# Cross-attention keys made in the first scan period and kept in HBM; rows and bias of a block requested ahead of its weights

**Profiler page.** One profiled execution on the slowest core, in us unless ns is written; L12 is line 12 of the kernel. 1 busy time (PEld: TensorE's weight loads), 2 busy tenths in 40 slices (PEclk: granted clock), 3 DMA queues, 4 the chain that ended last, 5 costly groups with the idle time before them and its releaser, 6 DMA issues. The chain is left out here.

```text
span 2165.9 us, 42625 instructions
## 1 busy us (share of the span) xinstructions
PE 1742.5 (80%) x12948; PEld 1089.2 (50%) x12973; DVE 1501.1 (69%) x4130; ACT 943.6 (44%) x3076; POOL 362.2 (17%) x301
## 2 busy tenths in 40 slices
PE   6667888978878876856668988879999999747876
PEld 2113444444444444633346665546666666636665
DVE  5997999699879974358848787826666666513555
ACT  3443455345425531227746565525444455312220
POOL 0661355045405530000000000000000000020101
PEclk8889999999999996557869899989999999959998
DMA  5220121112112211019000000000000000032220
GB/s 179 68 68 22 50 58 49 42 49 58 40 32 49 58 30 69 0 64 233 5 0 2 1 0 0 1 6 6 6 6 5 5 5 0 1 88 83 84 85 8
DMA packets 54940, 87.35 MB, mean 40 GB/s; under 512 B 16127, under 2 KB 32896, under 8 KB 52161
## 3 DMA queue, kind: packets, MB, share of 16 engines
q1 hardware_dynamic: 53024, 82.02, 13.8%
q0 software_dynamic: 1824, 4.21, 0.6%
HBM read 70.44 MB, written 14.46 MB: 39 GB/s over the span
## 5 line engine op out<-in xcount | busy, mean ns | idle before, releaser
L1703 POOL TENSOR_TENSOR scan_out<-scan_out,bc 128x512 f32<-128x512 f32 x256 | 324.2, 1267 | 469.1 <-DVE gs L1165 377.5
L1826 PE MATMUL ybank<-scan_out,ident 128*128 128x512 f32 x512 | 307.7, 686 | 106.8 <-POOL scan_out L1703 106.2
L1205 DVE TENSOR_TENSOR_SCAN scan_out<-gbank,dbx 128x512 f32<-128x512 f32 x256 | 313.2, 1223 | 12.9 <-ACT gbank L697 1.8
L1800 PE MATMUL cbank<-gs,a_part 128*128 128x8 f16 x5120 | 175.0, 167 | 30.5 <-DVE gs L1197 22.6
L1826 PEld LDWEIGHTS ybank<-scan_out,ident 128*128 128x128 f32 x512 | 80.7, 197 | 226.5 <-POOL scan_out L1703 226.4
L697 ACT ACTIVATE gbank<-ee,a_coef 128x504 f32<-128x504 f32 x256 | 174.8, 683 | 6.9 <-issue 6.8
L1169 DVE TENSOR_TENSOR dbx<-um,bc 128x504 f32<-128x504 f32 x256 | 175.9, 687 | 0.1
L1722 POOL DMA_INDIRECT xs_dram<-x_row,pos_u x16 | 15.7, 980 | 950.9 <-DVEq L1640 946.3
L1800 PEld LDWEIGHTS cbank<-gs,a_part 128*128 128x128 bf16 x5120 | 153.4, 98 | 38.7 <-DVE gs L1197 32.9
L712 ACT ACTIVATE s_cur<-cbank 128x16 f32<-128x16 f32 x256 | 47.1, 184 | 243.3 <-PE cbank L1800 243.3
L1793 PEld LDWEIGHTS cbank<-pparts,identb 128*128 128x128 bf16 x768 | 61.1, 103 | 140.3 <-issue 127.4
(11 more groups left out here) (288 smaller groups left out, 3538.6 us busy)
## 6 DMA issues: line engine op xcount, KB each, us to landing
bc<-bcd SPq DMA_DIRECT2D x64, 512.0 KB, 4.8
w<-in_w SPq DMA_DIRECT2D x11, 1024.0 KB, 5.0
xs_dram<-no_row SPq DMA_DIRECT2D x1, 8995.0 KB, 61.4
m_xs<-xs_dram SPq DMA_DIRECT2D x11, 257.0 KB, 5.2
xTc<-in_xT SPq DMA_DIRECT2D x4, 512.0 KB, 4.6
ctxT<-in_ctxT SPq DMA_DIRECT2D x1, 2048.0 KB, 13.7
xtk<-in_x_tok SPq DMA_DIRECT2D x4, 512.0 KB, 9.6
x_row<-x2c SPq DMA_DIRECT2D x32, 64.0 KB, 2.1
```

The lines of the kernel that those rows point to most:

```text
L1205: dve.tensor_tensor_scan(hh[:, u % 2].rearrange("p b t -> p (b t)"), gbank[u % 2][:, :], dbx[:, u % 2].rearrange("p b t -> p (b t)"), 0.0, ...
L1703: pool.tensor_tensor(hc[:, u % 2, :], hh[:, u % 2].rearrange("p b t -> p (b t)"), bc[:, u // 4, 1, :], ALU.mult).then_inc(hc_ready, 1)
L1800: ins = pe.matmul(cbank[u % 2][:, m * B:(m + 1) * B], a_parts[a][:, k, m * P:(m + 1) * P], gs2[:, g, k * B:(k + 1) * B], start=False, stop ...
L1826: pe.matmul(ybank[u % 4][:, :], ident[:, :], hc[:, u % 2, :], start=False, stop=True, skip_group_check=True).then_inc(hc_used, 1)
```

**Timings so far.**

- runs, median (lowest to highest): 2166.85 us (2165.59 to 2167.57), 3 runs
- profiled execution: 2167.83 us
- its span in the trace: 2165.9 us
- TensorE busy / weight loads: 1742.5 us (80%) / 1089.2 us (50%)
- VectorE, ScalarE, GpSimd busy: 1501.1 (69%), 943.6 (44%), 362.2 us (17%)
- DMA: 87.35 MB, mean 40 GB/s

**Task.**

```python
x = norm(x + selective_scan_block(x))        # 16 states per channel, 512 channels
x = norm(x + gated_recurrent_cell(x, ctx))   # one tanh state per time step
x = norm(x + quantised_ffn(x))
x = norm(x + causal_attention(x))            # 16 heads of 16
x = norm(x + cross_attention(x, ctx))        # 16 heads of 64, below
x = norm(x + routed_ffn(x))                  # 4 experts, below

def cross_attention(x, context):
    xn = layernorm(x) * gamma + beta
    q = (xn @ w_q).reshape(B, SQ, 16, 64)
    k, v = split(context @ w_kv, 2)          # 1024 columns each
    attn = softmax((q * 64 ** -0.5) @ k.T)
    return ((attn @ v) @ w_out + b_out) * tanh(gate)

def routed_ffn(x):
    e = argmax(x @ W_router)                 # one expert per token
    y = gelu(x @ W1[e] + b1[e]) @ Wo + bo + x
    return layernorm(y)
```

**Modification.** The keys leave cross-attention. The first half of the key and value weights is loaded at the start into the unused tile `x_row`. In the first period, step j of TensorE's loop gets one of two matmuls of a 128 x 512 piece of the keys (32 pieces, 64 steps); ScalarE copies a piece out every second step into one of four staging buffers, also in `x_row`, and waits, from the fifth piece on, until the store of the piece four before is done; SP stores each piece into a buffer in HBM (`kT_dram`). SP's stores stand behind the row loads, four per round. In this period the loops of SP, ScalarE and TensorE are written out. In cross-attention the keys of a batch are loaded from HBM into one of two buffers, as soon as the buffer's last scores are done; the tables of projections are rearranged. `context_sum` also waits for the last key product. In the last stage the rows and the bias of block i are requested ahead of the wait for the weight buffer, and the bias has a buffer for each block.

The core of the diff:

```diff
@@ -178,6 +178,9 @@
         half_m = sb("half_m", [P, 2])
         x_row = sb("x_row", [P, 16, D + 1])
         x_tok = x_row[:, :, 0:D]
+        spare = x_row[:, :, :].rearrange("p a d -> p (a d)")
+        wk_front = spare[:, 0:KD * XI].rearrange("p (k n) -> p k n", k=KD)
+        k_stage = spare[:, KD * XI:KD * XI + 4 * 512].rearrange("p (a c) -> p a c", a=4)
 
         ones = sb("ones", [P, P])
         prio = sb("prio", [P, 2, NE])
...
@@ -508,10 +518,10 @@
                            {1: [("out", -1, 7)], 2: [("q", 1, 7)], 3: [("ge", 1, 7)]}, ((0, 0, 6), (4, 1, 7))),
             [("out", B - 1, 7)]))
 
-        X_MID = {0: ("k", 0), 1: ("k", 2), 2: ("k", 3), 3: ("q", 0), 4: ("q", 2), 5: ("v", 0), 6: ("v", 2)}
-        X_LATE = {0: ("k", 1), 2: "xt", 3: ("q", 1), 4: ("q", 3), 5: ("v", 1), 6: ("v", 3)}
+        X_MID = {1: ("v", 1), 2: ("v", 2), 3: ("q", 0), 4: ("q", 2), 5: ("v", 3)}
+        X_LATE = {0: ("v", 0), 2: "xt", 3: ("q", 1), 4: ("q", 3)}
         plan_x = Plan(b_full, b_free, plan_a.end, staged(
-            [(key, 0, 7) for key in [("k", m) for m in range(4)] + ["xt"] + [("q", m) for m in range(4)]
+            [(key, 0, 7) for key in ["xt"] + [("q", m) for m in range(4)]
              + [("v", m) for m in range(4)]] + first_scores,
             attention_uses({p: [(key, 1, 7)] for p, key in X_MID.items()},
                            {**{p: [(key, 1, 7)] for p, key in X_LATE.items()}, 1: [("out", -1, 7)]},
...
@@ -539,6 +549,7 @@
                              (rows[:, :, :].rearrange("p a b -> p (a b)"), dr["rows"].broadcast_to([P, len(ROWS) * D]))):
                 sp.dma_start(dst, src).then_inc(in_w2, 16)
             sp.dma_start(ctxT[:, :, :], dr["ctxT"]).then_inc(in_ctx, 16)
+            sp.dma_start(wk_front[:, :, :], dr["w_xkv"][:, :, 0:XI]).then_inc(in_wk, 16)
             sp.dma_start(xtk[:, 0], dr["x_tok"][0]).then_inc(in_xtk[0], 16)
 
             def move_x2(c):
...
@@ -580,8 +591,25 @@
 
                     load_rows(0)
                 if s >= 2:
+                    if s == 2:
+                        for j in range(4):
+                            sp.wait_ge(k_stored[j], 16 * 8)
                     move_x2(s - 2)
-                if s < NCH:
+                if s == 0:
+                    def store_keys(g):
+
+                        m, c = g // 4, g % 4
+                        sp.wait_ge(k_copied, g + 1)
+                        sp.dma_start(kT_dram[2 * c:2 * c + 2, :, m, :].rearrange("b p c -> p b c"),
+                                     k_stage[:, g % 4, :].rearrange("p (b c) -> p b c", b=2)).then_inc(k_stored[g % 4], 16)
+
+                    for i in range(1, NS // 2):
+                        load_rows(i)
+                        for g in range(4 * (i - 1), 4 * i):
+                            store_keys(g)
+                    for g in range(4 * (NS // 2 - 1), 4 * (NS // 2)):
+                        store_keys(g)
+                elif s < NCH:
                     with sp.Fori(1, NS // 2) as i:
                         load_rows(i)
 
...
@@ -604,31 +633,42 @@
             sp.dma_start(blank, no_row[:, :].rearrange("p (o d) -> p o d", o=1).broadcast_to([P, NROWS // P, D + 1])).then_inc(filled, 16)
             ctx_b = dr["ctxT"].rearrange("p k (b c) -> p b k c", b=B)
             sp.dma_start(cT[:, :, :], ctx_b[:, 0]).then_inc(x_ctx, 16)
-
-            def next_context(b):
+            for j in range(2):
+                sp.dma_start(x_kT[:, j], kT_dram[j]).then_inc(x_k[j], 16)
+
+            def next_context(b, keys=True):
+                if keys:
+                    plan_x.wait_full(sp, ("s", NH - 1), b.near(-1))
+                    sp.dma_start(x_kT[:, 1 - b.slot], kT_dram[bass.ds(b.near(1).index, 1)].rearrange("o p m c -> (o p) m c"))\
+                      .then_inc(x_k[1 - b.slot], 16)
                 plan_x.wait_full(sp, ("v", 3), b)
                 nxt = b.near(1).index
                 sp.dma_start(cT[:, :, :], ctx_b[:, bass.ds(nxt, 1)].rearrange("p o k c -> p (o k) c")).then_inc(x_ctx, 16)
 
-            next_context(Batch(0))
+            next_context(Batch(0), keys=False)
             with sp.Fori(0, B // 2 - 1) as j:
                 next_context(Batch(1, j, True))
                 next_context(Batch(2, j, True))
             w, blocks = m_b, xs_dram.rearrange("(q h p) d -> q p h d", h=2, p=P)
             sp.wait_ge(m_tab, 1)
+            expert, block_at = {}, {}
+
+            def load_weights(i):
+                sp.dma_start(w_1[:, KD * (i % 2):KD * (i % 2) + KD, :], dr["w_1"][:, bass.ds(expert[i] * KD, KD), :]).then_inc(m_w1[i % 2], 16)
+
             for i in range(NBLK):
+                expert[i] = sp.value_load(blk_tab[0:1, 0, i:i + 1], min_val=0, max_val=NE - 1)
+                block_at[i] = sp.value_load(blk_tab[0:1, 1, i:i + 1], min_val=0, max_val=NROWS // S - 1)
+                if i == 0:
+                    load_weights(0)
+                    sp.wait_ge(m_sent, 16 * NTILE)
+                sp.dma_start(w["xs"][:, i], blocks[bass.ds(block_at[i], 1)].rearrange("o p h d -> (o p) h d")).then_inc(m_x[i], 16)
+                sp.dma_start(w["b1"][:, i, :], dr["b_1"][bass.ds(expert[i], 1), :].rearrange("o (m p) -> p (o m)", p=P),
+                             allow_slow_non_contiguous=True).then_inc(m_b1[i], 16)
                 if i >= 2:
                     sp.wait_ge(m_hid, 4 * (i - 1))
-                expert = sp.value_load(blk_tab[0:1, 0, i:i + 1], min_val=0, max_val=NE - 1)
-                block_at = sp.value_load(blk_tab[0:1, 1, i:i + 1], min_val=0, max_val=NROWS // S - 1)
-                sp.dma_start(w_1[:, KD * (i % 2):KD * (i % 2) + KD, :], dr["w_1"][:, bass.ds(expert * KD, KD), :]).then_inc(m_w1[i % 2], 16)
-                if i == 0:
-                    sp.wait_ge(m_sent, 16 * NTILE)
-                sp.dma_start(w["xs"][:, i], blocks[bass.ds(block_at, 1)].rearrange("o p h d -> (o p) h d")).then_inc(m_x[i], 16)
-                if i >= 3:
-                    sp.wait_ge(m_gel, 4 * (i - 2))
-                sp.dma_start(w["b1"][:, i % 3, :], dr["b_1"][bass.ds(expert, 1), :].rearrange("o (m p) -> p (o m)", p=P),
-                             allow_slow_non_contiguous=True).then_inc(m_b1[i % 3], 16)
+                if i >= 1:
+                    load_weights(i)
 
 
         @block.scalar
...
@@ -717,6 +757,15 @@
                             act.wait_ge(scans, 64 * s + j + 3)
                             act.activation(hstate[:, bass.ds(j, 1), :], hh[:, u % 2, :, TC - 1:TC].rearrange("p b o -> p o b"),
                                            ACT.Copy).then_inc(h_saved, 1)
+                        if s == 0 and u % 2 == 0 and j:
+                            keys_out(j // 2 - 1)
+
+                def keys_out(g):
+
+                    act.wait_ge(k_full, g + 1)
+                    if g >= 4:
+                        act.wait_ge(k_stored[g % 4], 16 * (g // 4))
+                    act.activation(k_stage[:, g % 4, :], cbank[g % 2][:, :], ACT.Copy).then_inc(k_copied, 1)
 
                 if s > 1:
                     act.wait_ge(x2_ready, s - 1)
...
@@ -728,9 +777,15 @@
                         own.did(act.activation(abar(j)[:, :, 0:1], ident[:, 0:B].rearrange("p (b o) -> p b o", o=1), ACT.Copy, scale=0.0))
                     own.wait()
                     decay_of(0, 0)
-                with act.Fori(0, NS // 2 - 1) as i:
-                    steps(i, False)
+                if s == 0:
+                    for i in range(NS // 2 - 1):
+                        steps(i, False)
+                else:
+                    with act.Fori(0, NS // 2 - 1) as i:
+                        steps(i, False)
                 steps(NS // 2 - 1, True)
+                if s == 0:
+                    keys_out(TC // 2 - 1)
                 if s < NCH:
                     nxt = s + 1 < NCH
                     act.preload_act_table_set("natural_log_exp_and_others")
...
@@ -984,16 +1033,12 @@
                     if key and not last:
                         if key == "xt":
                             normalised(nxt, "xt", "gam", "bet", x_xnT)
-                        elif key[0] == "k":
-                            x_keys(nxt, key[1])
                         elif key[0] == "q":
                             x_queries(nxt, key[1])
 
                 attention(b, last, beside)
 
             inverse_root("x0", b0)
-            for m in range(4):
-                x_keys(b0, m)
             normalised(b0, "xt", "gam", "bet", x_xnT)
             for m in range(4):
                 x_queries(b0, m)
...
@@ -1136,6 +1181,7 @@
             def context_sum():
 
                 dve.wait_ge(in_ctx, 16)
+                dve.wait_ge(k_full, TC // 2)
                 link(dve.tensor_tensor(kv[:, :, :], ctxT[:, :, :], ctxT[:, :, :], ALU.mult))
                 for k in range(KD):
                     for b in range(B):
...
@@ -1826,9 +1872,25 @@
                     pe.matmul(ybank[u % 4][:, :], ident[:, :], hc[:, u % 2, :], start=False, stop=True,
```

(63 more changed lines are left out.)

4 lines of the change are left out of this document (removed).

**Predicted.** Cross-attention and the last stage were taken as bound by TensorE, the first scan period by VectorE. Gains of 45, 7 and 44 us less 16 make 80 us off 2167.83, and runs 1 us lower: 2086, range 2068 to 2104.

**Effect.** The kernel now needs 3.6% less time.

The changed kernel takes 2088.23 us (median of 4 runs, 2086.81 to 2089.61) against 2166.22 us of the kernel before, measured beside it (4 runs). The ratio is 0.964 (95% interval 0.9623 to 0.9656). The forecast was 2086, in a range of 2068 to 2104. The profiled execution has a span of 2085.0 us, 80.9 less than before.

The account below looks back on a forecast made before the run.

Parts of the forecast that it names:

- Loop: Cross-attention loop: key groups' 7.4 us go, 1.5 becomes a wait, 0.5 gained; 6.4 us times 7 batches, 45 us.
- Rival (c): Cross-attention loop: VectorE takes over where a pair has no projection beside it; gain 4 us a batch, total 2103; chance 0.10.
- Ahead of the loop: First batch's keys before the cross-attention loop: 10.8 us gained, 3.6 given back for two slow groups; 7 us, bounds 5 to 10.
- Last stage: Rows and bias one block ahead: turns of 14.3 us instead of 19.27, 44 us gained, bounds 33 to 47.
- Rival (d): Last stage: weights become the wait in the rows' place, 30 of 44 us stay; total 2116; chance 0.05.
- First period: Keys made in the first scan period: 13 us for late stores, 2.5 cold start, 0.5 end; 16 us lost, bounds 3 to 27.
- The term that rested on an untraced store: First period: key copy waits for a store behind a row load; VectorE 1.9 us late seven times, 13 us lost.
- rival (a): First period: stores land in time, ScalarE never waits, only 3 us lost; total 2073; chance 0.17.
- The cold start: First period: TensorE about 5 us at half speed, half swallowed by buffers; 2.5 us lost.
- The end: First period: one last key product ahead of the last accumulation adds 0.5 us.
- (b): First period: clock stays as it is, some 19 of 64 steps at half speed, about 14 us more; total 2100; chance 0.12.
- (e): First period: TensorE stays at 1.2 GHz throughout, 64 steps cost 116 us against 96 gained; total 2187; chance 0.04.

Follow-up runs that it names:

- experiment 4: Changed kernel with the wait for the block before last moved back in front of rows and bias, which stay ahead of the weights; 2083.69 us.
- experiment 3: Changed kernel with SP's key stores put between the first period's row loads, in the order their data come ready; 2074.45 us, ratio 0.9555 to the kernel before.
- experiment 5: Changed kernel run once more, unaltered, for a second trace; 2087.54 us, ratio 0.9631 to the kernel before.
- experiments 6 and 7: On experiment 3's kernel: a value product ahead of pair 0's transposes, 2070.06 us; the next batch's norm one pair later, 2069.97 us.

**Why the prediction was right, and where it was not.**

The forecast's main mechanisms held in each of the three parts: keys out of TensorE's way, rows no longer waited for, stalls behind late stores. That the total lies some 2 us from the measured one is partly luck, as errors of 2 to 4.5 us in single terms cancelled.

- **Loop.** The key groups' 7.4 us went as said; the new wait was 1.06 us, where 1.5 were taken, so 6.85 us a batch came out instead of 6.4. The prediction's own rows give the smaller wait: 1561.15 + 0.6 - 1557.49 is 4.3 us, not 4.5, and 1.1 more than TensorE's 3.1. The first batch gained 9.0, 1.6 of it because its first key group had run slow before (1456.46 to 1459.89, 3.43 us instead of 1.83). TensorE waits for neither keys nor context in the loop, so the reloads cost nothing, as taken. Rival (c), VectorE takes over, is refuted by the 48.57 us spacing.
- **Ahead of the loop.** 4.8 us, below the bounds of 5 to 10. The 10.8 us in front of the transposes of normed rows came (10.7), and that groups run slow behind an idle stretch was read rightly off a row of before. But three groups ran slow, where two were taken, and the transposes took 1.11 us instead of 0.63, so 5.9 us were given back instead of 3.6. In the second trace of the same kernel two groups run slow, and the stretch gains 6.6 us (1426.63 to 1463.93).
- **Last stage.** 14.25 us a turn where 14.3 were worked out from passes alone; the end gave 1.8 instead of 1. Rival (d), the weights as the next wait, is refuted: PE waits for none. What the prediction did not separate, place and lead, experiment 4 did.
- **First period.** The term that rested on an untraced store held in mechanism: seven waits, each behind a row load. The store lands in 5.5 us, and 5.6 was taken (162.6 - 157.0). A store with no load close in front lands faster than the 3.2 us of rival (a), in 2.2 (experiment 3), but here nearly each has one. The landing is half of the matter: experiment 3 has stores of 4.8 us that nobody waits for, as they are issued right behind their copy. The Trainium skill (DMA: Bandwidth & Descriptors, Queues, rings and completion order) has a transfer's count land only after every earlier write of the same DMA engine. The traces agree: in experiment 3 the load issued at 64.27 lands at 69.1, and the store issued behind it at 64.97 lands at 69.8. The size was off: 11.2 us in place of 13, since six of the seven scans are late by 1.4 to 1.7 us and one by the 1.95 shown. The cold start took 1.3 us in place of 2.5: its 5 us at half speed had no row behind them, and granted clocks of 0.93 from 46 to 50 us and 0.65 from 50 to 54 give some 3.4. The end took 0.5, as said. So the three terms gave 13.0 us of the 16, and that 15.5 came out is luck: 1.4 at the start and 1.0 in the projection behind the period are not in the sum.
- **The clock in the first period.** Rivals (b) and (e) are refuted by the granted clock of 1.00. From 70 to 100 us two traces without key work have 0.85 and 0.89, and the seven with it 0.94 to 1.00. The Trainium skill (TensorE: Matmul & The Clock Gate, Part 1, What's actually happening) says that activity releases the throttle; the traces agree.
- **The steps that missed** are two. The term ahead of the loop was mis-sized, 4.8 us for 7. And the sum leaves out that stages which the change does not touch need not keep their length: the stretch from the first period to causal attention's end lost 3.7 us in this trace, and of the 15.5 us above 1.4 were lost ahead of the first scan. In other executions of the same code the last 400 us of that stretch lost up to 11 us or gained 0.6 (experiment 5). The three parts gave 84.6 us, 4.6 more than the forecast, and that stretch took 3.7 back.

**What to carry to other kernels.**

Where a small transfer has a waiter, read what stands in front of it in its queue before giving it more buffers or a block of lead. The row load lay behind 1 MB, and the store was issued some 11 us after its data were ready, behind loads that waited themselves. In both cases another order of the same requests removed the stall. Work moved into a slack engine should be priced against the step, and its copy and its store against their own engine and queue; it was the store's turn in the queue, not the product, that did not fit. When the binding engine loses work, look at what the next engine does just there: a norm one pair later, or a product one place earlier, gave 0.85 to 1.3 us a batch more.

**What was not expected of the hardware.**

The last 400 us ahead of cross-attention's norm, where TensorE is busy 80 to 84% of the time, ran at a granted clock of 0.81 to 0.89 over the same code in nine traces, and the stretch was longer the lower the clock, by up to 11 us. This is more than the change in the cross-attention loop is worth in a batch, and it moves the total without any edit. The intervals of the totals here are some 3 to 7 us to either side, so a change worth a few us, as in experiments 6 and 7, has to be read from its own stage in the trace. And a fuller TensorE from 70 to 100 us, in the first period, 26 of 30 us instead of 21, ran at a granted clock of 1.00 instead of 0.85, and at 0.94 to 1.00 in all seven traces with key work.
